# Complement of the masked step on GpSimd for six tiles of sixteen in a graph-attention layer

**Profile.** How to read it: one execution, slowest core, us unless ns; L and a number is a source line. 1 busy time by engine, 2 the same in 40 slices (tenths; PEclk the granted TensorE clock), 3 DMA queues, 4 the chain that set the end, 5 groups by cost and what they waited for, 6 DMA issues and landing times. The chain is left out here.

```text
span 2681.8 us, 88160 instructions
## 1 busy us (share of the span) xinstructions
PE 2277.1 (85%) x35590; PEld 2175.2 (81%) x35590; DVE 1869.3 (70%) x3035; ACT 1517.5 (57%) x1795; POOL 386.0 (14%) x317
## 2 busy tenths in 40 slices
PE   6569999999639999999661998998998996488887
PEld 5469999999639999999551998998998995377776
DVE  6869898988564444444267997997997996544444
ACT  5568887877502222222145998997997995122222
POOL 1000000000013333333100000000000000055554
PEclk9679999999559999999885998998998996599999
DMA  7741211210536222222222102002002004163333
GB/s 245 259 165 37 64 50 50 66 35 11 189 123 199 37 39 39 37 37 39 39 77 72 52 27 82 27 27 89 21 27 89 27 3 166 54 178 61 61 61 44
DMA packets 132072, 201.37 MB, mean 75 GB/s; under 512 B 22960, under 2 KB 83792, under 8 KB 131408
## 3 DMA queue, kind: packets, MB, share of 16 engines
q1 hardware_dynamic: 87504, 140.42, 15.9%
q0 software_dynamic: 27648, 38.36, 8.9%
q10 hardware_dynamic: 16512, 16.78, 1.8%
HBM read 140.79 MB, written 54.73 MB: 73 GB/s over the span
## 5 line engine op out<-in xcount | busy, mean ns | idle before, releaser
L647 PE MATMUL L1a_po<-L_UV,L1a_M 128*128 128x132 f16 x8192 | 727.5, 223 | 95.1 <-DVE L1a_M L589 95.1
L647 PEld LDWEIGHTS L1a_po<-L_UV,L1a_M 128*128 128x128 fp8e4 x8192 | 725.3, 99 | 95.7 <-issue 95.7
L649 PE MATMUL L1a_po<-L_UV,L1a_MB 128*128 128x66 f16 x8192 | 727.3, 194 | 0.0
L649 PEld LDWEIGHTS L1a_po<-L_UV,L1a_MB 128*128 128x128 fp8e4 x8192 | 723.3, 99 | 0.0
L557 ACT ACTIVATE L1a_SS<-L1a_SB,L_BIGD 128x1024 fp8e4<-128x1024 f32 x608 | 640.9, 1145 | 14.7 <-DVE L1a_M L589 12.7
L714 ACT ACTIVATE L0a_SS<-L0a_SB,L_BIGD 128x1024 fp8e4<-128x1024 f32 x384 | 412.9, 1144 | 82.2 <-DVE L0a_M L748 82.2
L589 DVE TENSOR_TENSOR L1a_M<-L1a_SS,L1a_MB 128x512 uint32<-128x512 uint32 x512 | 351.5, 687 | 49.9 <-PE L1a_po L649 17.6
L1251 ACT ACTIVATE L0e_GT<-L0e_HB 128x512 f32<-128x512 f32 x144 | 90.1, 629 | 413.0 <-DVE L0e_HB L1280 413.0
L579 DVE TENSOR_SCALAR L1a_SS<-L1a_SB,L_NEGD 128x1024 uint8<-128x1024 f32 x416 | 310.7, 748 | 18.0 <-issue 12.6
L811 PE MATMUL L0a_po<-L_UV,L0a_M 128*128 128x130 f16 x4096 | 259.4, 223 | 32.9 <-DVE L0a_M L746 22.2
L818 PE MATMUL L0a_po<-L_UV,L0a_M 128*128 128x65 f16 x8192 | 280.1, 194 | 0.0
(11 more groups left out here) (313 smaller groups left out, 2655.0 us busy)
## 6 DMA issues: line engine op xcount, KB each, us to landing
L0p_rows<-in_adj SPq DMA_DIRECT2D x32, 512.0 KB, 5.0
mask_t<-L0p_blk ACTq DMA_DIRECT2D x8, 2048.0 KB, 11.8
L0a_MB<-mask_t SPq DMA_DIRECT2D x16, 1024.0 KB
L0e_W<-in_L_ffn_W SPq DMA_DIRECT2D x16, 1024.0 KB, 7.0
L1a_SB<-L_s_rows SPq DMA_DIRECT2D x32, 512.0 KB
L1a_MB<-mask_t SPq DMA_DIRECT2D x16, 1024.0 KB
L0a_SB<-L_s_rows SPq DMA_DIRECT2D x16, 512.0 KB
L1e_W<-in_L_ffn_W SPq DMA_DIRECT2D x16, 512.0 KB, 4.9
```

What stands on the lines that cost most here:

```text
L647: nc.tensor.matmul(o[:, 0:2 * W], m1[:, u % NM, q, bi, bj], uv, start=j == 0 and at == 0, stop=j == NT - 1, skip_group_check=True)
L649: last = nc.tensor.matmul(o[:, 2 * W:3 * W], mb[:, t, q, bi, bj], uv[:, W:2 * W], start=False, stop=j == NT - 1, skip_group_check=True)
```

**Starting point.**

- time, median of 3: 2681.52 us (2675.82 to 2681.87)
- the profiled execution's own time: 2683.75 us
- its span: 2681.8 us
- PE / PEld busy over the span: 85% / 81%
- DVE / ACT busy over the span: 70% / 57%
- POOL busy over the span: 386.0 us (14%)
- matmuls of the changed stage, M1: 8192, busy 727.5 us
- matmuls of the changed stage, MB: 8192, busy 727.3 us

**Task.**

```python
Wh = jnp.einsum('hif,ni->hnf', W, x)
e_src = jnp.einsum('hnf,hf->hn', Wh, a_src)
e_dst = jnp.einsum('hnf,hf->hn', Wh, a_dst)
e = e_src[:, :, None] + e_dst[:, None, :]
e = jnp.where(e >= 0, e, 0.2 * e)
e = jnp.where(mask[None], e, -jnp.inf)
alpha = jax.nn.softmax(e, axis=-1)
out = jnp.einsum('hnm,hmf->hnf', alpha, Wh)
```

**Change tried.** For the tiles 1, 3, 5, 7, 9 and 11 of each head GpSimd subtracts M1 from MB, as 32-bit integers, into M0 (two new buffers). TensorE multiplies M1 of such a tile by the first 66 columns only, and three tiles later M0 by the last 66, which go into group 2. So group 1 gets nothing from these tiles and group 2 only the complement, and the difference of the two stays the same. VectorE's mask waits for GpSimd as well before it overwrites the M1 buffer of such a tile; the loads of MB wait for it too. ScalarE's part is the same.

```diff
@@ -495,6 +495,10 @@
     NS, NM, NSB = 4, 4, 4
     PARTS = 7
     ON_ACT = (7, 9, 11)
+    CUT = (1, 3, 5, 7, 9, 11)
+    LATE = 3
+    NC = len(CUT)
+    NM0 = 2
...
         M1 = sb("M1", [P, NM, 2 * IB], U8)
+        M0 = sb("M0", [P, NM0, 2 * IB], U8)
...
+        def cuts(u):
+
+            h, t = divmod(u, U)
+            return NC * h + sum(x < t for x in CUT)
...
                     wait_apart(sp, tally, summed, iu + (U * (H - 1) + 4 * (g + 1)))
+                    wait_apart(sp, tally, cut, ic + sum(t < 4 * (g + 1) for t in CUT))
...
                     dve.wait_ge(summed, iu + (C_SUM + u - NM + 1))
+                    if (u - NM) % U in CUT:
+                        dve.wait_ge(cut, ic + (NC + cuts(u - NM + 1)))
...
+        @block.gpsimd
+        def _(pool):
+            with pool.Fori(0, NB) as ib:
+                iu, ic = pool.snap(ib * (U * H)), pool.snap(ib * (NC * H))
+                for h in range(H):
+                    for n, t in enumerate(CUT):
+                        u, c = U * h + t, NC * h + n
+                        wait_apart(pool, tally, masked, iu + (C_MASKED + u + 1))
+                        wait_apart(pool, tally, cut_summed, ic + (c + 1))
+                        nc.gpsimd.tensor_tensor(M0[:, c % NM0, :].bitcast(I32), MB[:, t, :].bitcast(I32), M1[:, u % NM, :].bitcast(I32),
+                                                ALU.subtract).then_inc(cut, 1)
+
         @block.tensor
         def _(pe):
             pe.sem_inc(summed, C_SUM)
+            pe.sem_inc(cut_summed, NM0)
             m1 = M1[:].bitcast(F8).rearrange("p s (q m bi bj) -> p s q bi bj m", bi=2, bj=2, m=P)
             mb = MB[:].bitcast(F8).rearrange("p t (q m bi bj) -> p t q bi bj m", bi=2, bj=2, m=P)
+            m0 = M0[:].bitcast(F8).rearrange("p s (q m bi bj) -> p s q bi bj m", bi=2, bj=2, m=P)
             with pe.Fori(0, NB) as ib:
-                iu, ih = pe.snap(ib * (U * H)), pe.snap(ib * H)
+                iu, ih, ic = pe.snap(ib * (U * H)), pe.snap(ib * H), pe.snap(ib * (NC * H))
                 for h in range(H):
+
+                    def place(k):
+                        bank, at = divmod(k, PER)
+                        return po[:, h % 2, bank, at * 3 * W:(at + 1) * 3 * W]
 
                     pe.wait_ge(evacuated, ih + (h + 1))
                     for t in range(T):
                         u = U * h + t
+                        if t - LATE in CUT:
+                            c = NC * h + CUT.index(t - LATE)
+                            wait_apart(pe, tally, cut, ic + (NC + c + 1))
+                            for bj in range(2):
+                                j = 2 * (t - LATE) + bj
+                                uv = UV[:, h, j].rearrange("p g d -> p (g d)")
+                                for k in range(NI):
+                                    q, bi = divmod(k, 2)
+                                    last = nc.tensor.matmul(place(k)[:, 2 * W:3 * W], m0[:, c % NM0, q, bi, bj], uv[:, W:2 * W], start=False,
+                                                            stop=False, skip_group_check=True)
+                            last.then_inc(cut_summed, 1)
                         wait_apart(pe, tally, masked, iu + (C_MASKED + u + 1))
                         for bj in range(2):
                             j = 2 * t + bj
                             uv = UV[:, h, j].rearrange("p g d -> p (g d)")
                             for k in range(NI):
                                 q, bi = divmod(k, 2)
-                                bank, at = divmod(k, PER)
-                                o = po[:, h % 2, bank, at * 3 * W:(at + 1) * 3 * W]
-                                nc.tensor.matmul(o[:, 0:2 * W], m1[:, u % NM, q, bi, bj], uv, start=j == 0 and at == 0,
+                                o = place(k)
+                                if t in CUT:
+                                    last = nc.tensor.matmul(o[:, 0:W], m1[:, u % NM, q, bi, bj], uv[:, 0:W], start=False,
+                                                            stop=False, skip_group_check=True)
+                                    continue
+                                nc.tensor.matmul(o[:, 0:2 * W], m1[:, u % NM, q, bi, bj], uv, start=j == 0 and k % PER == 0,
                                                  stop=j == NT - 1, skip_group_check=True)
                                 last = nc.tensor.matmul(o[:, 2 * W:3 * W], mb[:, t, q, bi, bj], uv[:, W:2 * W], start=False,
                                                         stop=j == NT - 1, skip_group_check=True)
```

More of the change, by code:

```diff
@@ L512, in attention @@
         s_loaded = [sem(f"s_loaded{k}") for k in range(NSB)]
-        stepped_act, stepped_dve, summed, masked, evacuated, combined, parted = (sem(n) for n in
-            ("stepped_act", "stepped_dve", "summed", "masked", "evacuated", "combined", "parted"))
+        stepped_act, stepped_dve, summed, masked, evacuated, combined, parted, cut, cut_summed = (sem(n) for n in
+            ("stepped_act", "stepped_dve", "summed", "masked", "evacuated", "combined", "parted", "cut", "cut_summed"))
         C_SUM, C_MASKED, C_EV, C_COMB = U * H, U * NSB, 2, 2
+        def cuts(u):
+            h, t = divmod(u, U)
+            return NC * h + sum(x < t for x in CUT)
         block = ctx.enter_context(nc.Block())
@@ L521, in _ @@
             with sp.Fori(0, NB) as ib:
-                iu = sp.snap(ib * (U * H))
+                iu, ic = sp.snap(ib * (U * H)), sp.snap(ib * (NC * H))
                 def rows(h):
@@ L567, in _ @@
             dve.sem_inc(combined, C_COMB)
+            dve.sem_inc(cut, NC)
             with dve.Fori(0, NB) as ib:
                 iu, ih, isl, it = dve.snap(ib * (U * H)), dve.snap(ib * H), dve.snap(ib * (16 * H // NSB)), dve.snap(ib * NI)
-                ip, ik = dve.snap(ib * (H * PARTS)), dve.snap(ib * (H * K))
+                ip, ik, ic = dve.snap(ib * (H * PARTS)), dve.snap(ib * (H * K)), dve.snap(ib * (NC * H))
                 def step(u):
```

**Forecast.** The prediction took TensorE to set the pace before and VectorE, stopped by GpSimd, after: 21.5 + 6.2 = 27.7 us per head, 5.2 us more, 166 us over 32 heads, giving 2845 us, range 2655 to 2905.

**Effect.** Slower: a run takes 5.6% more time than it did.

The changed kernel takes 2829.26 us (median of 4, 2824.78 to 2831.16), against 2680.66 us before on the same chips: 148.6 us more, a ratio of 1.0556, 95% interval [1.0537, 1.0574]. The profiled span is 2829.5 us.

The account below looks back on a forecast made before the run.

Parts of the forecast that it names:

- TensorE set the pace, and the gain was capped at 1.0 us per head, 32 us in all: Second attention, within a block: TensorE needs 22.5 us per head, ScalarE and VectorE 21.5 each, so at most 32 us gained.
- The 2.6 us of matmul columns: TensorE, second attention: dropping 66 of 198 columns from six tiles per head saves about 2.6 us, leaving 19.9 us.
- A GpSimd operation holds VectorE for its own length, 1.03 us: SBUF access, second attention: each of six GpSimd operations per head stops VectorE for its length, 6.2 us per head.
- 1.5 times VectorE's own 687 ns: GpSimd operation of 512 words with two SBUF inputs: length estimated from VectorE's operation of that shape, 1.03 us.
- The sum: Second attention: VectorE needs 21.5 + 6.2 = 27.7 us per head, 5.2 more; 32 heads cost 166 us, about 2845 us.
- The other side, 2650 us: Second attention: GpSimd works beside VectorE without stopping it, heads fall to ScalarE's 21.5 us; chance of faster 0.22.

**Why the prediction was right.**

**The main cause.** Each GpSimd subtraction stops VectorE for about 1.03 us, six times per head, and VectorE had only 1 us per head to spare. So VectorE, not TensorE, sets the pace, and a head takes 27.25 us in place of 22.43. With GpSimd's part alone added to the kernel before, with two inputs and with no TensorE or VectorE instruction waiting for it, the kernel took 2816.3 us against 2678.4: 138 us lost, of the 149 us that the whole change loses. With TensorE's part alone (the new order of its matmuls, with the mask itself where the complement would stand, GpSimd idle and nothing waiting for it) it took 2644.9 us against 2682.5, so TensorE's part costs nothing.

**TensorE set the pace, and the gain was capped at 1.0 us per head, 32 us in all.** Right for a head. With the subtractions and the waits for them taken away the head fell from 22.43 to 21.44 us, with ScalarE busy for 99.64 of 100 us and VectorE idle for only 0.42 us per head. In all it gained 38 us and not at most 32, since the stretches at the ends of blocks fell by more, from 17.6 to 15.9 us. The 2.6 us of matmul columns that the change takes away per head are there: a matmul of 132 and one of 66 columns take 87 ns together from start to start, and two of 66 columns take 60. (The product printed in the prediction, 6 x 16 x 0.03, is 2.9; the unrounded 0.027 us gives 2.6.) But 1.6 us of them lie below the other engines.

**A GpSimd operation holds VectorE for its own length, 1.03 us.** That the two stop each other was right: VectorE's step (a comparison, 128x1024) took 1.77 us in place of 0.74 and its AND (of step and mask, 128x512) 1.75 in place of 0.68. That the hold is 1.03 us was luck. The prediction took 1.5 times VectorE's own 687 ns as GpSimd's length, a factor that no row gave; the subtraction's own span is about 1.40 us where it does not wait, and the hold is shorter than that span. The two errors cancelled: with the true length and a hold as long as it, the same sum would have been 21.5 + 6 x 1.40, 29.9 us per head, and some 2920 us in all, above the stated range. The six holds of one head in the changed kernel are 1.03, 1.07, 1.03, 1.09, 1.04 and 0.59 us, the last falling partly into a stretch in which VectorE waits anyway. They add up to 5.85 us; with the 21.4 us that a head takes without GpSimd's work, which are VectorE's own operations and 0.42 us of idle time, that makes 27.3, and 27.25 us were measured. The Trainium skill, page "SBUF — State Buffer", section "Who interferes with whom", says that the two share a port pair under an exclusive lock, which a VectorE operation with two SBUF inputs contends for only against a GpSimd operation that reads, and one in the two-port mode against any. The traces agree for the AND, which has two inputs: a subtraction held it, and a fill of GpSimd (a write of the same 512 words, in place of the subtraction) left it at 0.69 us. The step, which reads one tensor and one value per partition, was held by a subtraction and, for 0.38 us, by a fill. That fits the two-port mode; no row names the mode.

**The sum.** The prediction had 27.7 us per head and 5.2 us more for each of 32 heads, 166 us; 148.6 were measured. Two terms were a little large. The sixth hold counts for half, so a head costs 4.8 us more and not 5.2. And not every head pays it: the stretches between the starts of the first combining operation grew by 4.8 us in the 24 full ones (22.43 to 27.25), but by only some 2.2 us in the last of each block (17.6 to about 19.7), where VectorE has no next head to mask, and by 4.0 us from one block to the next (42.0 to 46.0), which holds the first head, with no combining in it. 24 x 4.81 + 4 x 2.2 + 3 x 4.0 is 136 us; the first head adds 8.7 us, from first AND to first combining.

**The other side, 2650 us.** That GpSimd would work beside VectorE freely did not happen. Its time was near: taking the subtractions away, with the mask in place of the complement, gave 2644.9 us.

**Still open.** The whole change costs 11 us more than the same six subtractions per head, each on two different tiles, added alone to the kernel before. The heads in the middle of a block are as long in both, and the traces place the difference at the ends of blocks. The last stretch of each block, between the starts of its last two first combining operations, takes 19.7 us on average and not 18.2, 6 us in all. TensorE's late matmuls are 0.4 us of that per block: the fourth block's stretch has nothing else and takes 18.5 us. In the other three TensorE pauses in the last 64 matmuls, once for 0.8 and twice for about 2.0 us, for nothing that the profile shows:

```profile
1686.84 0.19 PE L695 MATMUL L1a_po<-L_UV,L1a_MB 128*128 128x66 f16 x1
1688.86 0.22 PE L693 MATMUL L1a_po<-L_UV,L1a_M 128*128 128x132 f16 x1 [1.83 <-issue]
```

The first head grew by 8.7 us and not 6.0; it holds the one wait of VectorE for GpSimd, 4.5 us. The three stretches from block to block make the last 2 us. What causes the pauses was not followed, nor why a subtraction of a tile from itself holds VectorE for 0.79 us and not 1.03. For the step no run parts GpSimd's reading from its writing.

**What to carry to other kernels.**

An idle GpSimd is not free capacity when VectorE is 95% busy with operations that need the same SBUF access: charge each GpSimd instruction that reads SBUF to VectorE, here 1.03 us per subtraction of 512 words, against the slack that VectorE has (1 us per head), and not against what the faster engine saves. And before taking work from the engine that sets the pace, see how busy the next two are (ScalarE and VectorE were both over 95% busy): here 2.6 us of TensorE work were worth 1.0 us. A mean of 834 ns over operations of 0.68 and 1.75 us says little; the timeline shows which single ones were held.

**What the runs showed of the hardware that was not expected.**

- A GpSimd subtraction with the same tile as both inputs held VectorE for 0.79 us, with two different tiles 1.03 us, for the same 512 words.
- A fill by GpSimd (write only, 0.53 us) held a step of VectorE for 0.38 us about once per head and its AND not at all, and the time stayed at 2682.4 us.
- The hold (1.03 us) is shorter than the span of the GpSimd instruction that causes it (1.40 us).
- Both sides wait: nearly all subtractions of the changed kernel last from 1.40 to 2.09 us (a few up to 2.4), depending on what VectorE is doing as they start. The Trainium skill, page "GPSIMD Engine Reference", section "4.1 Engine selection", puts a GpSimd operation with two inputs at about twice VectorE's time. The traces agree with it for those of 1.40 us, beside 0.69 us for VectorE's AND of the same shape.
